# A gated attention and mixture-of-experts layer on eight cores: constants, casts, side work and first loads in another order

**Profiler page.** The page is one execution under the profiler, slowest core; times in us unless marked ns, Lnnn a source line. Parts: engine busy times, 40 slices in busy tenths (PEclk is TensorE's granted clock), DMA queues, the critical chain, the costliest instruction groups (busy, mean ns, idle before and its releaser), DMA issues. The chain is left out here.

```text
span 3175.5 us, 37413 instructions; the slowest of 8 cores (3080.4 to 3175.5 us)
## 1 busy us (share of the span) xinstructions
PE 2142.0 (67%) x14014; PEld 1229.8 (39%) x14077; DVE 2155.9 (68%) x3084; ACT 1797.4 (57%) x2299; POOL 842.2 (27%) x736
## 2 busy tenths in 40 slices
PE   2526766786787657666666676665766673499998
PEld 2313332232333335444544445443544451244443
DVE  4437655554557869989879898877888983545443
ACT  2737830132333668788877877866877882133221
POOL 0014311110122433323322344332333312033222
PEclk9757777798899878888887888886888886699999
DMA  6581076386996798999999989897999997365544
GB/s 167 209 190 23 21 197 105 63 122 142 125 130 141 156 206 211 187 193 201 203 227 192 195 201 196 207 204 172 203 193 197 191 198 227 122 209 158 159 123 120
DMA packets 182150, 530.66 MB, mean 167 GB/s; under 512 B 40282, under 2 KB 45018, under 8 KB 163010
## 3 DMA queue, kind: packets, MB, share of 16 engines
q0 software_dynamic: 78800, 328.99, 57.5%
q1 hardware_dynamic: 93378, 181.46, 17.6%
q10 hardware_dynamic: 9792, 17.83, 1.7%
HBM read 735.47 MB, written 144.97 MB: 277 GB/s over the span
## 5 line engine op out<-in xcount | busy, mean ns | idle before, releaser
L1064 PE MATMUL sco<-ar 128*128 128x0 bf16 (+1 forms) x4096 | 584.9, 307 | 217.7 <-DMA ar<-egu_w 157.5
L1064 PEld LDWEIGHTS sco<-ar 128*128 128x128 bf16 x4096 | 444.0, 111 | 318.2 <-issue 157.4
L696 POOL DMA_INDIRECT ar<-xn_own_d,ar x256 | 460.4, 1799 | 105.7 <-issue 61.9
L1079 PE MATMUL pb<-ar 128*128 128x0 bf16 (+1 forms) x2048 | 348.8, 305 | 60.5 <-ACT ar L1150 35.6
L801 DVE TENSOR_TENSOR ar<-ar 128x1024 f32<-128x1024 f32 x256 | 308.5, 1205 | 96.5 <-ACT ar L735 95.9
L1150 ACT CAST ar<-pb 128x512 bf16<-128x512 f32 x512 | 282.2, 599 | 98.1 <-PE pb L1079 97.5
L743 ACT ACTIVATE ar<-ar,s_expA 128x1024 f32<-128x1024 f32 x256 | 280.7, 1141 | 85.7 <-DMA ar<-L_d 84.3
L727 PE MATMUL pb<-ar,s_sel 96*128 96x512 bf16 x256 | 109.4, 427 | 306.4 <-ACT ar L735 289.0
L818 DVE TENSOR_TENSOR ar<-ar 128x1024 f32<-128x1024 f32 x256 | 312.0, 1219 | 0.6
L826 DVE TENSOR_TENSOR ar<-ar 128x1024 f32<-128x1024 f32 x256 | 312.3, 1220 | 0.0
L814 DVE TENSOR_TENSOR_SCAN ar<-ar,s_cry 128x1024 f32<-128x1024 f32 x128 | 300.2, 2346 | 0.2
(11 more groups left out here) (218 smaller groups left out, 3130.3 us busy)
## 6 DMA issues: line engine op xcount, KB each, us to landing
ar<-egu_w POOLq DMA_DIRECT2D x58, 2048.0 KB
out_all<-ar SPq DMA_DIRECT2D x256, 256.0 KB
ar<-edown_w POOLq DMA_DIRECT2D x58, 1024.0 KB
ar<-sgu_w POOLq DMA_DIRECT2D x32, 512.0 KB, 11.4
ar<-x_own SPq DMA_DIRECT2D x64, 256.0 KB, 5.7
egu_bf<-egu_w POOLq DMA_DIRECT2D x48, 256.0 KB, 15.1
ar<-egu_bf POOLq DMA_DIRECT2D x6, 2048.0 KB
ar<-tw_bf ACTq DMA_DIRECT2D x36, 256.0 KB, 2.7
```

The source lines that it names most:

```text
L696: g.indirect_dma_start(s_braw[ex % 2][:, sb, :], None, xn_own_d, IndirectOffsetOnAxis(s_gtT[:, gc:gc + 1], 0), bounds_check=last, oob_is_e ...
L1064: mm = t.matmul(out, s_wg[ex % 2][:, h, m * 512 + ic * 128:m * 512 + (ic + 1) * 128], rows, start=(h == 0), stop=(h == 7))
L1079: mm = t.matmul(out, s_eact[e % 2][:, i, ic * 128:(ic + 1) * 128], cols, start=(i == 0), stop=(i == 3))
```

**Starting point.**

- median of 3 runs: 3194.08 us (3193.01 to 3241.87)
- profiled execution, its time: 3177.09 us
- its span on the slowest core (core 1): 3175.5 us
- spans of the eight cores: 3080.4 to 3175.5 us
- busy on that core: PE 2142.0, DVE 2155.9, ACT 1797.4, POOL 842.2 us
- first part: 0 to about 205 us
- routing: about 205 to 430 us
- shared experts: about 430 to 1005 us; PE busy 435 us
- DVE waits for ACT's work on x in the down tiles, L1291: 62.7 us, 14 times
- routed experts: about 1005 to 2645 us
- last part: 2654 to 3176 us; its first score (L1500) at 2730.8 us

**Task.**

```python
def _L0_attn_ref(x, norm_w, v_w, v_b, mx_w, mx_b, h_w, h_b, gamma, beta, ...):
    def s6(u, xproj_w, dt_w, dt_b, A_log, D_p):
        x_dbl = u @ xproj_w.T
        dt, Bm, Cm = jnp.split(x_dbl, [DT_RANK, DT_RANK + DSTATE], axis=-1)
        dt = jax.nn.softplus(dt @ dt_w.T + dt_b)
        A = -jnp.exp(A_log)
        def step(h, inp):
            dt_t, B_t, C_t, u_t = inp
            dA = jnp.exp(dt_t[..., None] * A)
            h = dA * h + (dt_t * u_t)[..., None] * B_t[:, None, :]
            y = jnp.einsum('bdn,bn->bd', h, C_t)
            return (h, y)
        ...
        return ys.transpose(1, 0, 2) + u * D_p
    residual = x
    xn = rmsnorm(x, norm_w)
    v = silu(xn @ v_w.T + v_b)
    mx = silu(s6(xn, xproj_w, dt_w, dt_b, A_log, D_p))
    base = mx @ mx_w.T + mx_b
    u, zr, hx = jnp.split(base, [D, D + ZDIM + D], axis=-1)
    u = jax.nn.sigmoid(u)
    z, r = jnp.split(silu(zr), [ZDIM], axis=-1)
    z = z[..., None, :] * gamma + beta
    q, k = (z[..., 0, :], z[..., 1, :])
    ...
    bias = rel_pos_bias(alpha_rb, beta_rb, c)
    mask = jnp.triu(jnp.full((c, c), -jnp.inf, jnp.float32), 1)
    attn = jax.nn.softmax(q k^T * ZDIM ** (-0.5) + bias + mask)
    h = silu(hx + (attn @ v) * r @ h_w.T + h_b)
    return residual + u * (h - residual)

def _L0_ffn_ref(hidden_states, gate_w, shared_gate_w, shared_gate_up_w, shared_down_w, expert_gate_up_w, expert_down_w):
    # TOP_K = 8, CAPACITY = 512, E = 64, I = 512, Is = 2048, H = 1024
    gu = x @ shared_gate_up_w
    shared = _silu(gu[:, :Is]) * gu[:, Is:] @ shared_down_w
    shared = shared * jax.nn.sigmoid(x @ shared_gate_w)
    probs = jax.nn.softmax(x @ gate_w, axis=-1)
    w, idx = jax.lax.top_k(probs, TOP_K)
    w = w / jnp.sum(w, axis=-1, keepdims=True)
    # pos: place of a token in its expert's queue, over all 16384 tokens
    buf = zeros((E, CAPACITY + 1, H)).at[e_flat, slot].set(x[tok])
    gu_e = jnp.einsum('ech,ehf->ecf', buf, expert_gate_up_w)
    act = _silu(gu_e[..., :I]) * gu_e[..., I:]
    out_e = jnp.einsum('eci,eih->ech', act, expert_down_w)
    y = out_e[e_flat, slot] * w_flat[:, None]     # dropped where pos >= CAPACITY
    return (y.reshape(T, TOP_K, H).sum(axis=1) + shared).reshape(B, S, H)

xn = _layernorm(x)                                # x is 8 x 2048 x 1024, f32
x = x + _L0_attn_ref(xn, ...) + _L0_ffn_ref(xn, ...)
```

**Modification.**

- First part: four tiles of x and the four constants that the first tiles need are loaded first, with a semaphore of their own; the wait for all constants moves behind two groups of tiles.
- Routing: every fourth cast of a chunk moves from ScalarE to VectorE. At the start of the recurrence ScalarE copies the spread rows before it computes the first decays.
- Shared experts: the side work is spread over 28 units, 4 table columns at a time, with 8 one-hot buffers instead of 3. From turn 16 three pairs of accumulators rotate instead of two. The recurrence's steps are spread over what follows unit 28. The down tiles no longer add x; they add the mean, and the last part adds x with one more VectorE operation for each half tile.
- The casts in DRAM beside the shared experts are gone. All routed experts load f32 weights; the 33 pieces of the last part are cast behind the loads of routed experts 2 to 34.
- Last part: the cosine and sine tables are loaded whole behind the first input, into the space of two big weights; the bias rows are worked out on GpSimd, and the three big weights are issued by GpSimd ahead of its gathers.

The diff, cut to its core (address regions and indices that follow from these are left out):

```diff
@@ -280,7 +281,8 @@
 
     late = [(s_onesf, "ones_f"), (s_onesb, "ones_bf"), (s_tri, "tri_excl_bf"), (s_iotr, "iota_r"), (s_iotc, "iota_c"),
             (s_tokv, "tokval"), (s_xrow, "xrow"), (A_log, "A_log")]
-    NC = len(consts) + len(late) + 2
+    EARLY = ["cpool", "identity_bf", "identity", "norm_w"]
+    NC = len(consts) - len(EARLY) + len(late) + 2
...
@@ -293,12 +295,17 @@
 
         @block.sync
         def _(s):
-            for k in range(2):
+            for k in range(4):
+                s.dma_start(out=s_xn[k], in_=x_own[k * 128:(k + 1) * 128, :]).then_inc(S(f"x_in{k}"), 16)
+            for nm in EARLY:
+                for tt, src in consts:
+                    if src is din[nm]:
+                        s.dma_start(out=tt[:, :], in_=src).then_inc(S("early_in"), 16)
+            for k in range(4, 8):
                 s.dma_start(out=s_xn[k], in_=x_own[k * 128:(k + 1) * 128, :]).then_inc(S(f"x_in{k}"), 16)
             for tt, src in consts:
-                s.dma_start(out=tt[:, :], in_=src).then_inc(S("const_in"), 16)
-            for k in range(2, 8):
-                s.dma_start(out=s_xn[k], in_=x_own[k * 128:(k + 1) * 128, :]).then_inc(S(f"x_in{k}"), 16)
+                if not any(src is din[nm] for nm in EARLY):
+                    s.dma_start(out=tt[:, :], in_=src).then_inc(S("const_in"), 16)
             for tt, nm in late:
                 s.dma_start(out=tt, in_=din[nm]).then_inc(S("const_in"), 16)
             s.dma_start(out=s_before, in_=din["before"].rearrange("p (b c) -> p b c", b=7)).then_inc(S("const_in"), 16)
@@ -339,10 +346,7 @@
 
         @block.tensor
         def _(t):
-            t.wait_ge(S("const_in"), 16 * NC)
-            for h in range(8):
-                mm = t.matmul(pb[6][:, 0:E], s_onesf, s_gate[:, h, :], start=(h == 0), stop=(h == 7))
-            mm.then_inc(S("gm_pe"), 1)
+            t.wait_ge(S("early_in"), 16 * len(EARLY))
             for what, i in FIRST:
                 if what == "X":
                     for k in range(4 * i, 4 * i + 4):
@@ -362,6 +366,10 @@
                         mm.then_inc(S("tf_pe"), 1)
                 elif what == "XP":
                     if i == 0:
+                        t.wait_ge(S("const_in"), 16 * NC)
+                        for h in range(8):
+                            mm = t.matmul(pb[6][:, 0:E], s_onesf, s_gate[:, h, :], start=(h == 0), stop=(h == 7))
+                        mm.then_inc(S("gm_pe"), 1)
                         t.wait_ge(S("w_in"), 16 * 3)
                         t.wait_ge(S("setup_dve"), 2)
                     else:
@@ -390,8 +398,7 @@
 
         @block.scalar
         def _(a):
-            a.wait_ge(S("const_in"), 16 * NC)
...
@@ -482,23 +492,19 @@
                     n += 4
                     v.wait_ge(chain, n)
                     v.reciprocal(s_rr[:, 1, c4], s_tmp[:, c4]).then_inc(S("rr_dve"), 1)
+                elif what == "X":
                     if i == 0:
-                        v.wait_ge(S("const_in"), 16 * NC)
-                        v.tensor_scalar(s_ndtb[:, :], dt_b[:, :], -1.0, None, OP.mult).then_inc(S("setup_dve"), 1)
-                        v.tensor_scalar(s_qg[:, :], g0[:, :], sc128, None, OP.mult)
-                        v.tensor_scalar(s_qb[:, :], b0[:, :], sc128, None, OP.mult)
-                        v.wait_ge(S("gm_pe"), 1)
-                        v.scalar_tensor_tensor(s_gwc, pb[6][:, 0:E].unsqueeze(1).broadcast_to([128, 8, E]), -1.0 / D, s_gate,
-                                               OP.mult, OP.add).then_inc(S("setup_dve"), 1)
...
                     v.wait_ge(S("stat"), i + 1)
                     v.tensor_tensor(s_nmr2[:, c4], s_nmr[:, c4], s_s2[:, c4], OP.mult).then_inc(chain, 1)
-                    v.tensor_scalar(s_rs1[:, c4], s_rstd[:, c4], 1.0, None, OP.add)
-                    n += 2
+                    v.tensor_copy(s_mu[:, c4], s_mv[:, c4, 0])
+                    v.scalar_tensor_tensor(s_rs1[:, c4], s_mv[:, c4, 1], EPS, s_rstd[:, c4], OP.add, OP.mult).then_inc(chain, 1)
+                    n += 3
...
@@ -510,6 +516,14 @@
                 elif what == "XP":
                     cols = slice(i * 512, (i + 1) * 512)
                     d = s_pd[64:96]
+                    if i == 0:
...
+                        v.tensor_scalar(s_qg[:, :], g0[:, :], sc128, None, OP.mult)
...
@@ -592,7 +610,8 @@
     TB = pb[4]
     SP = pb[7]
     EO = [pb[5], pb[6]]
-    PAIR = [(pb[1], pb[2]), (pb[3], pb[4])]
+    PAIR2 = [(pb[1], pb[2]), (pb[3], pb[4])]
+    PAIR3 = PAIR2 + [(pb[0], pb[5])]
     RB = [pb[5], pb[6]]
...
@@ -604,13 +623,21 @@
             SEQ.append(("V", q - 2))
     SEQ += [("V", 14), ("V", 15), ("FB", 0)]
     units = [(hf, f, sd) for hf in range(2) for f in range(16) for sd in range(2)]
-    for m in range(8):
-        SEQ += [("F", 2 * m), ("F", 2 * m + 1), ("UP", units[m])]
-    SEQ.append(("TI", 0))
-    for m in range(8):
-        SEQ += [("TT", 2 * m), ("TT", 2 * m + 1), ("UP", units[8 + m])]
+    side = [("F", k) for k in range(16)] + [("TI", 0)] + [("TT", k) for k in range(32)]
+    weigh = {"F": 3.7, "TI": 2.0, "TT": 2.4}
+    done, ready = 0.0, []
+    for m in range(28):
+        while side and done <= m * 138.0 / 27:
+            what, k = side.pop(0)
+            SEQ.append((what, k))
+            done += weigh[what]
+            if what == "TT":
+                ready.append(k)
+        SEQ.append(("UP", units[m]))
+        SEQ += [("TP", k) for k in ready]
+        ready = []
     SEQ += [("TE", 0), ("FW", 0)]
-    work = [("UP", u) for u in units[16:32]] + [("DN", k) for k in range(8)]
+    work = [("UP", u) for u in units[28:32]] + [("DN", k) for k in range(8)]
     work += [("UP", u) for u in units[32:]] + [("DN", k) for k in range(8, 16)]
...
         nn, g = divmod(q, 4)
         gh, c2 = divmod(ph, 2)
         return ph, c2, nn, g, (4 * gh + g) * NST + nn
 
+    def PAIR(n):
+        return PAIR2[n % 2] if n < 16 else PAIR3[(n - 16) % 3]
+
     with nc.Block() as block:
         def free_pair(t, n):
 
-            if n >= 2:
-                t.wait_ge(S("pair_free"), n - 1)
+            if n == 18:
+                t.wait_ge(S("route_dve"), ROUTE["bias"])
+            elif n >= 2:
+                t.wait_ge(S("pair_free"), n - 1 if n < 18 else n - 2)
...
@@ -682,11 +717,7 @@
         def load_wg(g, ex):
             if ex >= 2:
                 g.wait_ge(S("eg_pe"), 8 * (ex - 1))
-            src = din["egu_w"][ex]
-            if ex in PRE:
-                g.wait_ge(S("ecast"), 16 * 12 * len(PRE))
-                src = egu_bf[PRE.index(ex) * 128:(PRE.index(ex) + 1) * 128, :].rearrange("p (c f) -> p c f", c=8)
-            g.dma_start(out=s_wg[ex % 2], in_=src).then_inc(S(f"wg_in{ex % 2}"), 16)
+            g.dma_start(out=s_wg[ex % 2], in_=din["egu_w"][ex]).then_inc(S(f"wg_in{ex % 2}"), 16)
 
...
@@ -842,8 +873,6 @@
                         s.wait_ge(S("route_dve"), ROUTE["table"])
                     else:
                         store_dn(s, i - 1)
-                    for d in range(2):
-                        s.dma_start(out=s_xb[d], in_=x_own[i * 128:(i + 1) * 128, d * 512:(d + 1) * 512]).then_inc(S(f"xb_in{d}"), 16)
             store_dn(s, NO - 1)
             load_at = {}
             for ph in range(1, 4):
@@ -873,23 +902,9 @@
                 if c == 8:
...
-                    g.wait_ge(S("xt_act"), c - 9)
+                    g.wait_ge(S("xt_dve" if (c - 2) % 4 == 3 else "xt_act"), cast_at(c - 2))
                 g.indirect_dma_start(s_xs[c % 2], None, din["xrest"], IndirectOffsetOnAxis(s_xrow[:, c - 8:c - 7], 0),
...
-            pieces = [(tw_bf[k * 128:(k + 1) * 128, :], din["tail_w"][k * 128:(k + 1) * 128, :], "wcast") for k in range(NTW)]
-            for m, ex in enumerate(PRE):
-                for k in range(8):
-                    pieces.append((egu_bf[m * 128:(m + 1) * 128, k * 1024:(k + 1) * 1024], din["egu_w"][ex, :, k, :], "ecast"))
-                for k in range(4):
-                    pieces.append((edown_bf[m * 128:(m + 1) * 128, k * 1024:(k + 1) * 1024], din["edown_w"][ex, :, k, :], "ecast"))
-            cast = 0
-
-            def cast_until(n):
-                for k in range(cast, n):
-                    out, src, sem = pieces[k]
-                    g.dma_start(out=out, in_=src).then_inc(S(sem), 16)
-                return n
 
             def load_gu(u):
                 g.dma_start(out=s_wgu[u % 2], in_=din["sgu_w"][(u % 16) * 128:(u % 16 + 1) * 128, :].rearrange(
@@ -906,7 +921,8 @@
                             other_rows(loaded)
                         loaded += 1
                 elif what == "FB":
...
@@ -914,15 +930,9 @@
                 elif what == "UP":
                     hf, f, sd = i
                     u = 16 * hf + f + 2
-                    if sd == 1:
+                    if sd == 1 and u < 32:
                         g.wait_ge(S("up_pe"), 2 * (u - 1))
-                        if u < 32:
-                            load_gu(u)
```

(161 more changed lines are left out.)

68 lines of the change are left out of this document (17 added, 51 removed).

**After the run.** New time over old: 0.9704, so faster.

The changed kernel takes 3106.61 us (median of 4 runs, 3088.4 to 3186.55) against 3201.73 us before (median of 4, 3193.01 to 3241.87). The ratio is 0.9704, with a 95% interval of 0.9663 to 0.9746: 3% faster. The forecast was 3120 us. The profiled execution took 3088.4 us, its slowest core (core 1 again) 3086.6 us, against 3175.5 us before.

A forecast was written before the change was run, and what follows sets the result against it. The prediction took no engine to bound the whole span and added by stage: 15 + 15 + 85 + 25 - 70 = 70 us less, 3124 us. It predicted 3120 us, range 3050 to 3195.

The forecast's parts named there:

- Shared experts, forecast 85 us: Shared experts, 430 to about 1005 us: DRAM casts and x waits gone, third accumulator pair, side work over 28 units; 85 us less.
- TensorE's 435 us of work as fixed: Shared experts, 430 to about 1005 us: TensorE was said to work about 435 us of that span.
- one burden on the shared part: Shared experts: DRAM casts fill the DMA, share 0.99 from 800 to 900 us, and TensorE waits 51.4 us for sgu_w.
- Routed experts, forecast a loss of 70 us: Routed experts, 1000 to 2645 us: moved tail casts and six experts' lost bf16 sources, partly hidden, charged 70 us together.
- 69 us for the 33 moved casts: Routed experts: 33 tail casts now run there, each 256 KB output costing 2.1 us at 126 GB/s, 69 us in all.
- up to 45 for the lost bf16 sources: Routed experts: six experts lose bf16 sources, 18 MB cast during loading again; 45 us if wholly bound by DMA.
- the hiding: Routed experts: VectorE, busy 175 of 200 us, hides part of either cast cost, so both are charged 70 us together.
- The two full prices of the prediction: Routed experts wholly DMA-bound: 69 us and another 45 us arrive; with shared gain only 40 us, about 3213 us.
- Routing, forecast 15 us less: Routing, 240 to 400 us: ScalarE busy 34 of every 40 us; fourteen 1.9 us casts move to VectorE; 15 us less.
- First part, forecast 15 us less: Start: TensorE waits 40.2 us for the last constant; afterwards four x tiles and four small constants suffice; 15 us saved.
- Last part, forecast 25 us less: Last part: first score waits 54.9 us; tables now come first, 30 us, less about 5 for the added VectorE operation.
- the bias work in series ahead of the gathers: Last part: bias work and gather queue sit in series on GpSimd, so 30 us counted against the 54.9 us wait.

**Why the prediction was right in its sum and wrong in most of its terms.**

The forecast was 3120 us and the kernel takes 3106.61 us, but that closeness is luck: it rests on errors that cancelled. On the slowest core 219 us was won in the first part and the shared experts where 100 us was forecast. Against the 119 us that were not foreseen stood 49 us more lost in the routed experts than forecast and 50 us that routing and the last part did not give. The gain comes from the shared part, 583.0 to 391.7 us. Two sources share these 191 us: with the DRAM casts put back into the changed kernel the part took 474.9 us, so 83 us are the casts' and 108 us the order's. The casts' 83 us are more than paid back in the routed experts, which take 136 us less with the casts put back. So the main cause that the kernel is faster is the new order of the work in the shared part, 108 us.

**Shared experts, forecast 85 us, measured 191.** The causes named (casts, x, third pair, side work) all took part; the size was not right. The step that failed took TensorE's 435 us of work as fixed, so that only the idle time could shrink. That idle time did fall, from 147 to 26 us. But the same matmuls also went from 436.4 to 365.9 us, because the granted clock rose from 0.80 and 0.89 in the two halves to 0.95 and 0.98. The clock followed the gaps: with the side work and its products put back beside and ahead of the first 16 units, the first half took 225.4 us instead of 147.6, and its matmuls 178.4 us at 0.81 instead of 131.9 us at 0.95. TensorE's weight loads then waited 56.5 us for VectorE's one-hot tiles, against 2.1 us. So the placing of the side work is worth 78 us, 31 us of idle time and 47 us of matmul time; how much of it is the spread and how much the products' place behind their unit was not tried. The Trainium skill (TensorE: Matmul & The Clock Gate, "Why this matters for your kernels") advises to leave no idle gaps between bursts of matmuls, since idling brings the lower clock back. The trace agrees in direction: with 31 us more idle time the granted clock was 0.81 instead of 0.95. With two accumulator pairs instead of three the part grew by 17 us. With x left out of the down tiles of the kernel before, the second half fell by 33 to 37 us on the four cores whose clock was not lowered in that run, and by 16 us on core 1. These sizes come from different kernels and need not add up to the 108 us.

**The casts.** The prediction treated them as one burden on the shared part. They are two. In the kernel before, giving up only the 72 pieces (the bf16 copies of six experts' weights) took the shared part from 583.0 to 499.3 us and cost the routed experts 24 us; that kernel took 3098.29 us in one run, against 3145.96 to 3206.68 us of the kernel before on the same chip. Taking the other 33 pieces out of the shared part as well changed it by 1.4 us. What the casts held up was TensorE's supply of weights: it waited 51.4 us for the shared experts' weights sgu_w in the kernel before, 14.5 us without the 72 pieces, and 64.7 us with all casts put back into the changed kernel against 6.9 us without them.

**Routed experts, forecast a loss of 70 us, measured 119.** Here the term was under-charged (92 to 119 us on the eight cores). The prediction reckoned 69 us for the 33 moved casts, up to 45 for the lost bf16 sources, and let VectorE's load hide a good part. The step that failed is the hiding. Moved in the kernel before, the 33 casts cost 87 us on core 1, 2.6 us each (53 to 93 us on the eight cores, which has the 69 us inside), and 82 of the 87 us stand in TensorE's wait for expert weights, 168.6 us without the 33 casts and 250.9 us with them (157.5 us in the kernel before, 265.7 in the changed one); the DMA share was 0.96 without them already. The lost bf16 sources cost only 24 us (7 to 27). The two full prices of the prediction, 69 + 45 = 114 us, would have come near the total, though with too little for the first and too much for the second. Both casts changes together, alone on the kernel before, made it 1.2% slower: ratio 1.0122, interval 1.0054 to 1.019. So moving the 33 casts is a part of this change that lost time, and the rest paid for it; the changed kernel with all casts put back took 3037.14 us, against 3170.64 us of the kernel before on the same chip. The changed kernel with only the 33 casts put back was not tried.

**Routing, forecast 15 us less, measured 4 us more.** The step "ScalarE is busy 34 of 40 us, so relief shortens the stage" failed. ScalarE did 22 us less. But the casts wait for gathered rows, and GpSimd issues a gather only when one of two buffers is free. This loop was there before and stayed: GpSimd waited 126.4 us for a cast before and 122.4 us after, ScalarE 45.1 and 43.6 us for rows. VectorE, which works through its list in order, now sat 51.8 us waiting for such rows too, which held up its part of the recurrence and the top-8 work behind it. That the stage is held by this loop is argued from these waits; it was not tried by itself.

**First part, forecast 15 us less, measured 27.** The mechanism was right and the size was short. TensorE starts its transposes at 32.9 us instead of 51.6, and the rest of the part shortened by another 9 us.

**Last part, forecast 25 us less, measured 7 us more on the slowest core.** The first score comes 39 us sooner after the experts' end (85.8 to 46.5 us), since the tables now come first, but the first weighted sum only 21 us sooner where 30 was forecast. The prediction had named the bias work in series ahead of the gathers and mis-sized it. The work takes 48 us on GpSimd (2582 to 2630 us of the trace) where VectorE needed 16, the clearing of the gather buffers follows with 8, and only then do the gathers start, 92 us after the experts' end where they had started after 18. Of the 18 us that are so lost again between the first score and the first weighted sum, TensorE sat idle for 6.3 ahead of that sum and for 8.7 behind a VectorE operation that took 10 us, as told below. The later rise, 404.1 to 432.1 us, is put down to that execution: kernels with the same last part took 396.1 to 405.3 us on the same core, and the added VectorE operation costs 0 to 12 us on three other cores.

**What to carry to other kernels.**

Work out a stage's floor at the clock it would have without its gaps, not at the clock it shows: side work crowded ahead of a few units cost 78 us here, more of it by slower matmuls than by waiting. A transfer that is free beside one stage can cost its full time in another: on core 1 the 33 casts cost nothing beside the shared experts and 2.6 us each behind the expert loads, where the DMA share was 0.96. When one change bundles several moves, a forecast of the sum that comes true proves none of the terms; time the stages apart, and on more than one core, before a difference of 30 us is given to an operation.

**What the runs showed of the hardware.**

A VectorE operation of 0.54 us took 10 us while GpSimd issued two transfers and then cleared buffers. The timeline of the changed kernel, VectorE first and then GpSimd:

```profile
2629.59 1.40 DVE L1668 TENSOR_SCALAR ar<-ar,s_qg,s_qb 128x512 bf16<-128x512 f32 x1 [1.63 <-ACT ar L1611]
2630.91 10.00 DVE L1669 TENSOR_SCALAR ar<-ar,s_g_col,s_b_col 128x512 bf16<-128x512 f32 x1
```

```profile
2630.66 1.88 POOL L1421 DMA_DIRECT2D ar<-tw_bf  x2
2632.52 8.11 POOL L1494 MEMSET ar<- 128x1024 bf16 x9
```

The operation begins 1.6 us before the nine clears, while GpSimd issues two transfers, and ends 0.3 us behind them. It held back the next score: TensorE waited 8.69 us for it. In four more runs with this last part (casts put back, side work moved, two pairs, the added operation left out) the longest of the four such operations on core 1 took 10.0 us as well, and with the last part of the kernel before, where the clears meet no such operation, 0.54 us. It is not this one line: on core 5 of the kernel with the side work put back the operation just ahead of it (L1668, 0.54 us before) began 1.2 us into the clears and took 7.20 us, ending 0.3 us behind them, and L1669 after it took 0.53 us. The Trainium skill (GPSIMD Engine Reference, "Specifications") lists GpSimd's SBUF interfaces as shared with VectorE, with contention for some kinds of VectorE instructions. The trace agrees in the direction, and its number is 10.0 against 0.54 us.

The same small work is slower on GpSimd, by a factor that depends on the operation. In the bias work a tensor_tensor of 3x1024 f32 took 2.11 us there against 1.21 us on VectorE, and a tensor_scalar of 3x1024 bf16 2.83 us against 0.47 us.
